# Routing statistics written into the rows' own columns, and three re-ordered boundaries, in a pre-norm attention and mixture-of-experts layer

**Profile.** How to read it: one execution, slowest core, us unless ns; L and a number is a source line. 1 busy time by engine, 2 the same in 40 slices (tenths; PEclk the granted TensorE clock), 3 DMA queues, 4 the chain that set the end, 5 groups by cost and what they waited for, 6 DMA issues and landing times.

```text
span 1453.5 us, 47879 instructions
## 1 busy us (share of the span) xinstructions
PE 1346.4 (93%) x18797; PEld 912.7 (63%) x18797; DVE 1116.8 (77%) x3166; ACT 959.3 (66%) x1929; POOL 459.2 (32%) x852
## 2 busy tenths in 40 slices
PE   5999979999999999999999999997899779999996
PEld 3666633555555555555555555553688669999996
DVE  5888759899899989999999998995387645555553
ACT  4777634788788788888888887886322245555553
POOL 3222411323222322323232323232267722222222
PEclk9999987999999999999999999999998779999998
DMA  5999983486667766565756575744677332222220
GB/s 174 288 272 279 233 267 61 69 150 142 140 127 161 127 128 107 99 107 97 107 98 108 95 111 83 113 85 114 216 248 253 130 107 72 65 72 72 73 64 25
DMA packets 161215, 194.04 MB, mean 133 GB/s; under 512 B 60509, under 2 KB 125022, under 8 KB 157792
## 3 DMA queue, kind: packets, MB, share of 16 engines
q1 hardware_dynamic: 141312, 163.00, 51.6%
q0 software_dynamic: 6480, 16.92, 3.2%
q10 hardware_dynamic: 13200, 11.06, 2.5%
HBM read 112.77 MB, written 78.27 MB: 131 GB/s over the span
## 4 chain that ended last, share of the span: by engine, by line
PE 78%; DVE 6%; DMA 6%; SPq 3%; issue 2%; ACT 2%; POOL 2%; ACTq 0%; DVEq 0%; POOLq 0%
PE psum L1046 17%; PE psum L1024 16%; PE psum L990 16%; PE psum L1628 9%; PE psum L1641 8%; PE psum L642 7%; DVE masked_row L957 4%; PE psum L653 3%; DMA qst<-rsum_dram 2%; ACT pT L895 1%; DMA kparts<-parts 1%; PE psum L1616 1%; POOL dealt L1232 1%; SPq L117 1%; SPq L115 1%
## 5 line engine op out<-in xcount | busy, mean ns | idle before, releaser
L957 DVE CUSTOM_DVE_ANT_0 masked_row<-psum,causal 128x128 bf16<-128x128 f32 (+7 forms) x1024 | 713.9, 754 | 67.5 <-PE psum L990 64.7
L895 ACT ACTIVATE pT<-psum 128x512 f32<-128x512 f32 (+2 forms) x1248 | 617.5, 575 | 140.0 <-PE psum L1024 135.0
L1024 PE MATMUL psum<-qst,kst 99*32 99x512 bf16 (+14 forms) x6144 | 420.9, 316 | 28.7 <-ACT pT L895 15.5
L990 PE MATMUL psum<-kst,qst 96*32 96x512 bf16 (+14 forms) x6144 | 402.0, 319 | 11.0 <-DVE mneg L957 8.8
L1046 PE MATMUL psum<-pT,vst 128*32 128x512 f32 (+3 forms) x3072 | 340.2, 490 | 3.6 <-issue 2.4
L990 PEld LDWEIGHTS psum<-kst,qst 96*32 96x32 bf16 x6144 | 187.0, 97 | 158.7 <-DVE mneg L957 72.8
L1024 PEld LDWEIGHTS psum<-qst,kst 99*32 99x32 bf16 x6144 | 184.0, 95 | 160.0 <-ACT pT L895 79.9
L835 POOL TENSOR_SCALAR_AFFINE_SELECT pT<-pT 128x512 f32<-128x512 f32 x256 | 161.7, 638 | 384.7 <-ACT pT L895 384.5
L1628 PE MATMUL psum<-hT_m,vst 128*128 128x128 f32 x1136 | 140.6, 278 | 0.0
L1513 POOL DMA_INDIRECT out<-aT,token_m x71 | 69.9, 984 | 207.0 <-DVE aT L1558 202.9
L1628 PEld LDWEIGHTS psum<-hT_m,vst 128*128 128x128 f32 x1136 | 134.8, 195 | 0.1
(11 more groups left out here) (138 smaller groups left out, 1230.8 us busy)
## 6 DMA issues: line engine op xcount, KB each, us to landing
qst<-qparts SPq DMA_DIRECT2D x192, 128.0 KB, 6.2
kst<-kparts SPq DMA_DIRECT2D x192, 128.0 KB, 6.5
attn_dram<-oT SPq DMA_DIRECT2D x64, 256.0 KB, 4.6
qparts<-parts SPq DMA_DIRECT2D x64, 192.0 KB, 4.7
kparts<-parts SPq DMA_DIRECT2D x32, 384.0 KB, 5.5
rows_m<-dealt SPq DMA_DIRECT2D x71, 130.0 KB, 2.1
xt<-L_attn_x_in SPq DMA_DIRECT2D x16, 512.0 KB, 5.7
xz_dram<-xz SPq DMA_DIRECT2D x16, 512.0 KB, 4.1
```

Source lines behind the costliest of these rows:

```text
L895: act.activation(pT[:, n % 3, h0:h0 + nh, 0:cols], psum[:, 4 + number % SB, 0:nh * cols].rearrange("p (h n) -> p h n", h=nh), ACT.Exp, sca ...
L957: dve.tensor_tensor_reduce(masked_row[:, buf, a * cols:(a + 1) * cols], flat[:, at0:at0 + cols], causal[:, S - cols:S], -1.0, 3e38, ALU.ad ...
L990: mm = pe.matmul(dst[c0:c0 + STRIP, at0 + t0:at0 + end], q[:, c0:c0 + STRIP], kst[0:KROWS, slot, h, t0:end], start=True, stop=(t1 < cols o ...
L1024: mm = pe.matmul(psum[c0:c0 + STRIP, 4 + number % SB, a * cols + skip:(a + 1) * cols], kst[0:MROWS, slot, h0 + a, j * P + c0:j * P + c0 + ...
```

**Old kernel.**

- time, median of three runs: 1450.0 us (1446.01 to 1453.23)
- profiled execution: its own time, its span: 1455.3 us, 1453.5 us
- busy: TensorE (matmul), VectorE, ScalarE, GpSimd: 1346.4, 1116.8, 959.3, 459.2 us
- TensorE busy in 60 to 140 us / 180 to 200 us / 1000 to 1020 us: 80.00 of 80 / 13.29 of 20 / 12.06 of 20 us
- DMA share in 20 to 60, 60 to 100, 100 to 140 us: 0.76, 0.93, 0.95
- DMA share in 140 to 160, 160 to 180, 180 to 200 us: 1.00, 1.05, 1.07
- TensorE's wait for `mT`'s transfer in 1010 to 1200 us: 6.7 us, one wait
- a projection chunk in the chain of waits, 19 to 155 us: one every 11.19 us

**Computes.**

```python
# _layernorm: over the last axis, with eps 1e-5
x = x + attn_ref(_layernorm(x))      # a second layernorm (with w, b), q, k, v, causal softmax, wo, + its own input
x = x + ffn_ref(_layernorm(x))

# ffn_ref, h of shape (tokens, 256)
logits = (h @ w_red) @ wg_n.T        # wg_n: rows of wg at length 1
gates = softmax(logits); score = max(gates); idx = argmax(gates)
o = gelu(h @ W1[idx] + b1[idx]) @ W2[idx] + b2[idx]
return o * score[:, None]
```

**Change tried.** In routing the aggregation writes mean and variance into columns 258 and 259 of each row, where before it wrote a tile `mv_r`; GpSimd no longer copies the mean, and reads the variance from the row before it overwrites it with the reciprocal deviation. In projections the stacks of groups 0 and 1 are loaded in six portions of four transfers, one after each chunk of `i` = 1 to 3, and ScalarE evacuates the first chunk's transposes (`evacuate(0, 0)`) ahead of the second chunk's scaling (`scaled(0, 1)`). At the end of attention the loads for the first four routing chunks stand ahead of the sums' transfers, of the half-group's store and of the next group's `mT`, and wait for the inverse sums of ten pairs where it was 14 and 15.

```diff
-def load_stack(eng, stacks, group):
+def load_stack(eng, stacks, group, blocks=range(6)):
     for part, times in Q_ROWS:
         for k in range(times):
+            if row // HD not in blocks:
+                row += HD
+                continue
             eng.dma_start(qst[row:row + HD, slot] ...
...
                 for u in range(2):
                     chunk(i, u)
-                    if i == N2 - 3:
-                        for v in range(2):
-                            sp.wait_ge(parts_out[v], 96)
-                            sp.wait_ge(v_out[v], 32)
-                        load_stack(sp, stacks, u)
+                    if 1 <= i <= 3:
+                        if i == 1 and u == 0:
+                            for v in range(2):
+                                sp.wait_ge(parts_out[v], 96)
+                                sp.wait_ge(v_out[v], 32)
+                        for group in range(2):
+                            load_stack(sp, stacks, group, (2 * (i - 1) + u,))
...
-            for u in range(2):
-                scaled(0, u)
+            scaled(0, 0)
             evacuate(0, 0)
+            scaled(0, 1)
             split(0, 0, (0, 1), (1, 0))
...
                 if group + 2 < GROUPS:
                     load_stack(sp, stacks, group + 2)
+                else:
+                    sp.wait_ge(pv_done, STRIPS * NU * group)
+                    sp.wait_ge(tail["rsum_out"], 16 * (B + 2))
+                    for n in range(EAGER):
+                        if n // 2 == group - (GROUPS - 2):
+                            load_attention(sp, feed, n)
+                            load_residual(sp, feed, n)
                 if group % 2 == 0 and group:
                     load_sums(sp, tail, group // 2 - 1)
...
                             load_max(group + 1, half)
-                if group >= GROUPS - 2:
-                    sp.wait_ge(pv_done, STRIPS * NU * group)
-                    sp.wait_ge(tail["rsum_out"], 16 * ((group - 1) // 2))
-                    for n in range(EAGER):
-                        if n // 2 == group - (GROUPS - 2):
-                            load_attention(sp, feed, n)
-                            load_residual(sp, feed, n)
             store(GROUPS - 1, 1)
...
-        mv = sb("mv_r", [P, 2, CT, 2])
...
                 wait(pool, var_ready, n + 1)
-                pool.tensor_copy(rows[:, n % RU, :, D + 2], mv[:, n % 2, :, 0])
-                pool.tensor_scalar(ve[:, n % 2], mv[:, n % 2, :, 1], EPS, None, ALU.add).then_inc(ve_ready, 1)
+                pool.tensor_scalar(ve[:, n % 2], rows[:, n % RU, :, D + 3], EPS, None, ALU.add).then_inc(ve_ready, 1)
...
                 for t in range(CT):
-                    last = dve.bn_aggr(mv[:, n % 2, t], stats[:, t])
+                    last = dve.bn_aggr(own[:, t, D + 2:D + 4], stats[:, t])
                 last.then_inc(var_ready, 1)
```

**Outcome.** Run time went down by 1.3%.

The changed kernel takes 1431.75 us (median of four runs, 1428.15 to 1435.29) against 1451.59 us before: a ratio of 0.987 with a 95% interval of 0.9831 to 0.9909, 19.8 us less. A second comparison on another occasion gave 1433.57 us against 1448.47 us, ratio 0.990 (0.9876 to 0.9924), 14.9 us less. The profiled execution of the changed kernel took 1435.29 us, its span is 1433.6 us, 19.9 us under the span of before.

What follows compares the result with a forecast made beforehand. TensorE was taken to pace the projections after the start, with waits on stores and the maxima's transfer at stage ends; savings 1 + 3.5 + 5 + 6 + 1.5 = 17 us gave 1433, shaded to 1434 us, range 1423 to 1446.

Steps and rivals of the forecast that it cites:

- the end of attention: End of attention: TensorE's 6.7 us wait for the maxima's transfer, queued behind ten routing loads, shrinks; 6 us saved.
- the projections' end: End of projections: 9 us lost as parts wait for stores; 5 us counted, since moved transfers may fill the buffers' slack.
- the start: Start of projections: first chunk's evacuation moves from 17.78 to near 14.2 us, TensorE setting the pace thereafter; 3.5 us saved.
- the copy: Routing: GpSimd's dropped copy counts only in the closing scatters, 0.2 us for each of two or three chunks, about 1 us.
- The strongest way to the other side: Projections, 50 to 140 us: portions saturate queues, every chunk waits for stores, some 15 us lost, 1455 us; slower: chance 0.06.
- emptier queues: Routing: after the earlier first loads, its next loads meet emptier queues; 1 to 2 us saved, 1.5 in the sum.

**Why the prediction was right in its sum, and where its terms were not.**

The time fell by 14.9 to 19.8 us, in the range of 1423 to 1446 us that was forecast, and the forecast saving of 17 us lies between the two comparisons. The main cause is two changes of order on SyncE's queue: at the end of the projections portions of four stack transfers in place of bursts of twelve, and at the end of attention the loads for routing issued earlier. With the two bursts and the old place of routing's loads put back, and everything else as changed, the kernel takes 1448.42 us, no different from before (ratio 0.9985, 0.996 to 1.0009) and 14.9 us above the changed kernel beside it. That interval leaves room for a gain of up to 5.8 us by the earlier evacuation and the statistics, which this kernel keeps. With the bursts alone put back the kernel took 1436.47 us, with the loads' old place alone 1435.65 us; neither interval is clear of the changed kernel's, so what each is worth is read from the lengths of the stages.

That the sum came so close is in part luck: 4 us too few at the projections' end stood against up to 3.4 us too many, at the start (up to 1.2), for the copy (0.7) and in routing (1.5, not shown).

**The projections' end: forecast 5 us, measured 9. This term was mis-sized.** The prediction saw 9 us in the stall and gave 4 of them back, since the six portions would go where the DMA share was 0.93 already. The share did rise, to between 1.03 and 1.07 from 60 to 160 us, but no part waited for a store: with the portions the way from the first chunk's products to attention's first matmul took 172.73 us in four different profiles, with the bursts 181.77 to 181.98. A full queue is not yet a stall. A chunk writes its parts only when the stores of the chunk two before have landed, so what counts is how long a single store is held up. With portions the slowest store of k's parts landed 7.2 to 7.7 us after its issue in four profiles; with bursts of twelve stack transfers, late or early, the slowest took 10.4 to 11.6 us. The kernel before shows what such a burst does (stretches: length, busy times, granted clock, DMA share, GB/s):

```profile
152.00:156.00 4.00, 4.00 (x19) 3.29 (x18) 3.84 (x8) 3.94 (x8) 0.00 (x0) 1.00 1.06 137
156.00:160.00 4.00, 4.00 (x10) 1.71 (x9) 2.16 (x9) 2.77 (x6) 2.28 (x6) 1.00 1.06 129
...
164.00:168.00 4.00, 4.00 (x17) 2.96 (x16) 2.39 (x4) 4.00 (x10) 0.00 (x0) 1.00 1.06 392
```

At the same share of 1.06 the queues move 129 to 137 GB/s during the burst and 392 GB/s after it. The first burst keeps the rate at 129 to 141 GB/s for 12 us; in the changed kernel a portion brings it down to 140 to 160 GB/s for one such stretch of 4 us, and the next is back at 377 to 390 GB/s. The bursts moved early, after the second pair of chunks, stalled the projections as well, by 6.7 us: the portions are the larger part of the gain, the earlier place the smaller. Portions late were not run.

Not all of the 9 us was waiting. In the kernel before TensorE waited 6.7 us ahead of the last chunk's q and k products, and these then took 9.20 us, where they took 6.88 us in the changed kernel (a stretch as above, then start, us, what):

```profile
180.00:200.00 20.00, 13.29 (x41) 7.47 (x40) 6.75 (x11) 10.08 (x20) 8.01 (x2) 0.83 1.07 312
...
195.78 9.20 PE psum L642 x16
```

The granted clock was 1.00 until 192 us; after this idle time it was 0.50 to 0.51 from 196 to 200 us, the lower of its two levels (1.2 of 2.4 GHz), and 1.00 again from 200 us. In the changed kernel TensorE did not wait there, and the clock stayed at 1.00. So the stall cost 6.7 us of waiting and 2.3 us of slower matmuls; with the bursts put back at the old place it was 6.2 and 3.0 us, with early bursts 4.7 and 2.0 us.

**The strongest way to the other side did not come.** It had every chunk between 50 and 140 us waiting for its stores; in the changed kernel TensorE is busy for 100 of the 100 us from 60 to 160 us.

**The start: forecast 3.5 us, 2.3 to 3.5 measured.** The evacuation started 3.67 us earlier, as computed. How much of it arrived differs from profile to profile. In three of seven profiles with the new order the first chunk's products took 8.76 to 8.84 us, little more than the 8.65 us before. In the other four they took 9.40 to 9.99 us, as TensorE ran slowly for longer: in the slowest the weight loads came 0.85 us apart until about 21 us, where they later come 0.43 us apart. The products ended at 24.48 to 25.70 us in the seven, at 28.00 us in the one profile of before. This order was not undone alone.

**The end of attention: forecast 6 us, 3 to 7 measured.** The transfer of the maxima, 12 KB, stood behind ten loads for routing. With these loads issued earlier TensorE's wait fell from 6.7 us to 1.3 and 1.6 us; with the old place put back alone it was 4.1 us, with the stacks' bursts put back as well 6.3 us. The stretch from attention's last but one group to routing fell from 44.30 us to 37.35 and 38.46 us. Two things the prediction did not have. The loads did not leave the maxima's way: they now stand ahead of the first half-group's maxima instead of the second's; that transfer takes 8.82 us from issue to landing, but TensorE waits only 1.3 us for it. And in the kernel before the granted clock fell after the wait, to 0.54 from 1012.6 to 1016 us, while it stayed at 1.00 in the changed kernel's first profile and fell, to 0.66 from 980 to 985 us, in its second. The Trainium skill, in "DMA: Bandwidth & Descriptors", section "Queues, rings and completion order", says that on each DMA engine the descriptors of a ring are consumed in ring order; by that rule a small transfer starts behind the large ones issued before it on the same queue. The trace agrees: the 12 KB took 12.16 us from issue to landing just behind the ten loads.

**Routing: forecast 1 us for the copy and 1.5 us for emptier queues; 0.3 us and nothing clear measured.** These steps failed. For the copy the prediction rounded up: 0.2 us for each of two or three chunks is 0.4 to 0.6 us, not 1. The copy matters only after the last load has landed, and there its absence gives 0.33 us over two chunks, 27.61 us against 27.94 to 28.00. The earlier loads cut VectorE's wait for the sums from 5.1 to 0.8 us, and routing still took 137.62 us against 137.09. Its last load lands 109 to 110 us after its first matmul in both, since SyncE issues the loads of the chunks after the fourth only once attention's last store is out, and from there on their own pace counts. Routing took 135.73 to 138.68 us in the five profiles with early loads and 137.09 to 140.99 us in the three with late loads; the ranges overlap, so a gain of 1.5 us is neither shown nor excluded.

**The last stretch, which no term forecast.** From the last scatter to the end it was 1.30 us shorter than before. In eight profiles it took either 285.10 to 285.24 us or 286.24 to 286.68 us, without any order by what was changed, and the cause stays open.

**What to carry to other kernels.**

Where a queue is shared, cut a prefetch into portions that are shorter than the buffers' slack and lay them between the stores, rather than ask whether the queue has room on the average: a DMA share of 1.07 cost nothing here, and two bursts of twelve transfers at much the same share cost 7 to 9 us. Price a stall of TensorE by more than its wait: 6.7 us of waiting cost 9.0 us here, as the granted clock was lower after it. A small transfer that an engine waits for belongs ahead of bulk loads on its queue. An instruction of an engine that waits anyway is worth only what it takes behind the last wait: 16 copies of 0.2 us gave 0.3 us.

**What the runs showed of the hardware.**

The time of attention's 30 steady groups differs from profile to profile by up to 10 us, 730.60 to 740.47 us, and between the two profiles of the very same changed kernel by 7.6 us. The shortest group takes 23.85 or 23.86 us in each; single groups take up to 4.0 us more, the eleventh in all eight profiles (by 1.5 to 3.8 us), others in some profiles and not in others. In one such group of the changed kernel, of 27.26 us, TensorE's waits show one that nothing in the profile ends:

```profile
PE psum L1030 <- issue: 1.9, 1, 1.9
PE psum L1030 <- ACT pT L901: 0.2, 1, 0.2
```

The next group, of 23.90 us, has no such wait. So a difference of spans of a few microseconds between two profiles says little here, and stage lengths outside attention say more: the projections' 172.73 us came out the same to the hundredth in every profile with portions.

While the stacks' bursts ran, the queues were full at about a third of the rate of the other traffic (129 to 152 GB/s against 381 to 392 in the kernel before). Each stack transfer writes 16 partitions. The Trainium skill, in "SBUF — State Buffer", section "Door 1: The DMA port swizzle", says that a transfer's rate depends on how many of 16 ports its partitions reach; 16 neighbouring partitions reach four, which by the page's 436 GB/s would be an estimate of 109 GB/s. The bursts ran above that, at 129 to 152 GB/s, and no run here changed the partitions, so that cause is not shown.

At the start the granted clock stands at 1.00 in the profile's rows both while the weight loads come 0.85 us apart and when they come 0.43 us apart, so the rows do not say what made TensorE slow there; before it, it had been idle but for eight transposes. In the kernel before the weight loads of the last chunk also came 0.85 us apart, from 196.80 to 199.36 us, and there the rows show a granted clock of 0.50 to 0.51. That suggests the lower level at the start as well, and it is not shown.
